# Sum passes of a four-layer GNN: the last rounds in five steps per body, self-loop products after the table

## The edit

In the second and third tail a body now passes in five steps: relu and transposes (with addition and statistics) one step later than its columns are final, norm in the next, transposes back and relu in the next, table product in the next, and evacuation and store in the next. In each step VectorE adds the quad ahead of the statistics of the body, where it had the statistics first. The self-loop products leave all tails: they run in a loop of their own after the tail, on `acc` (in the second tail the finished hidden state is written to `acc` for that), double-buffered in two PSUM banks; VectorE waits for the last of them before the next pass's first round. The gathers do not wait for them.

```diff
-        STEPS = SLOT_QUADS + 3
+        STEPS = NBODY + LAG + 5
...
-                    nc.tensor.matmul(loop_ps(i), w_loop[1][:, :], flat_of(hid_t, i), start=True,
-                                     stop=True).then_inc(w["multiplied_loop"], 1)
...
-                    nc.scalar.activation(acc[:, cols_of(i)], loop_ps(i), ACT.Identity,
-                                         bias=bias_loop[1][:, 0:1]).then_inc(w["looped"], 1)
...
+                def pe_loops(pe, n, weights):
+                    if n == 2:
+                        pe.wait_ge(c2["emptied_act"], NB)
+                        pe.wait_ge(c2["emptied_dve"], NB)
+                    else:
+                        pe.wait_ge(w["hidden"], nth(n, NBODY))
+                    for i in range(NBODY):
+                        if n == 2:
+                            pe.wait_ge(loop["ready"], i + 1)
+                        if n > 2 or i >= 2:
+                            pe.wait_ge(loop["emptied"], (n - 2) * NBODY + i - 1)
+                        moving = flat_of(y, i) if n == 2 else acc[:, cols_of(i)]
+                        nc.tensor.matmul(loop_ps(i), weights[:, :], moving, start=True,
+                                         stop=True).then_inc(loop["multiplied"], 1)
+
+                def act_loop_in(act, i):
+                    if i >= 2:
+                        act.wait_ge(loop["multiplied"], i - 1)
+                    nc.scalar.activation(flat_of(y, i), acc[:, cols_of(i)], ACT.Relu).then_inc(loop["ready"], 1)
+
+                def act_loop_out(act, n, i, bias):
+                    act.wait_ge(loop["multiplied"], (n - 2) * NBODY + i + 1)
+                    nc.scalar.activation(acc[:, cols_of(i)], loop_ps(i), ACT.Identity,
+                                         bias=bias[:, 0:1]).then_inc(loop["emptied"], 1)
...
+                def dve_loops(dve, n):
+                    dve.wait_ge(loop["emptied"], (n - 1) * NBODY)
...
+                    if n == 3:
+                        nc.scalar.activation(acc[:, cols_of(i)], hps(i), ACT.Relu).then_inc(w["hidden"], 1)
+                        return
...
-                        pe.wait_ge(w["looped"], i)
-                        last = nc.tensor.matmul(loop_ps(i), w_self[:, :], flat_of(hid_t, i), start=True, stop=True)
...
+                def at(s, lag):
+                    return LAG + lag <= s < LAG + lag + NBODY
+
                 def pe_tail(pe, n):
                     for s in range(STEPS):
-                        if LAG + 2 <= s:
-                            pe_back(pe, n, s - LAG - 2)
+                        if at(s, 3):
+                            pe_back(pe, n, s - LAG - 3)
                         if s < SLOT_QUADS:
                             pe_quad(pe, n - 1, LAST, s)
-                        if LAG <= s < LAG + NBODY:
-                            pe_turn(pe, n, s - LAG)
-                        if LAG + 2 <= s:
-                            pe_table(pe, n, s - LAG - 2)
+                        if at(s, 1):
+                            pe_turn(pe, n, s - LAG - 1)
+                        if at(s, 4):
+                            pe_table(pe, n, s - LAG - 4)
 
                 def act_tail(act, n):
-                    for s in range(STEPS):
-                        if LAG + 2 <= s:
-                            act_hidden(act, n, s - LAG - 2)
-                        if LAG + 1 <= s < LAG + 1 + NBODY:
-                            act_root(act, n, s - LAG - 1)
-                            act_norm(act, n, s - LAG - 1)
-                        if LAG <= s < LAG + NBODY:
-                            act_finish(act, n, s - LAG)
-                        if LAG + 2 <= s:
-                            act_loop(act, n, s - LAG - 2)
+                    for s in range(STEPS + 1):
+                        if at(s, 1):
+                            act_finish(act, n, s - LAG - 1)
+                        if n == 4 and at(s, 5):
+                            act_gat(act, s - LAG - 5)
+                        if at(s, 3):
+                            act_hidden(act, n, s - LAG - 3)
+                        if at(s, 2):
+                            act_root(act, n, s - LAG - 2)
+                            act_norm(act, n, s - LAG - 2)
 
                 def dve_tail(dve, n):
                     dve_build(dve, n - 1, LAST, 0)
-                    for s in range(STEPS):
-                        if LAG + 1 <= s < LAG + 1 + NBODY:
-                            dve_stats(dve, n, s - LAG - 1)
+                    for s in range(STEPS + 1):
+                        if n == 3 and at(s, 5):
+                            dve_typ(dve, s - LAG - 5)
                         if s + 1 < SLOT_QUADS:
                             dve_build(dve, n - 1, LAST, s + 1)
-                        if LAG + 1 <= s < LAG + 1 + NBODY:
-                            dve_scale(dve, n, s - LAG - 1)
+                        if at(s, 2):
+                            dve_scale(dve, n, s - LAG - 2)
                         if s < SLOT_QUADS:
                             dve_add(dve, n - 1, LAST, s)
-                        if n == 3 and LAG + 2 <= s:
-                            dve_typ(dve, s - LAG - 2)
+                        if at(s, 1):
+                            dve_stats(dve, n, s - LAG - 1)
...
                         pe_rounds(pe, 1)
                         pe_wide_tail(pe)
+                        pe_loops(pe, 2, w_loop[1])
                         pe_rounds(pe, 2)
                         pe_tail(pe, 3)
+                        pe_loops(pe, 3, w_self)
```

More of the change, by code:

```diff
@@ L692, in sum_block @@
                 hps = lambda i: ps[:, 3, 0:blocks_of(i) * P]
-                loop_ps = lambda i: ps[:, 4, 0:blocks_of(i) * P]
+                loop_ps = lambda i: ps[:, 4 - i % 2, 0:blocks_of(i) * P]
                 counted = sem("counted")
@@ L697, in sum_block @@
                     "finished", "turned", "added", "stat", "var", "root", "scaled", "normed", "back", "hidden",
-                    "looped", "multiplied", "emptied", "split")}
+                    "multiplied", "emptied", "split")}
+                loop = {nm: sem(f"s_loop_{nm}") for nm in ("ready", "multiplied", "emptied")}
                 c2 = {nm: sem(f"s2_{nm}") for nm in
-                      ("hidden", "looped", "multiplied_loop", "multiplied", "emptied_act", "emptied_dve")}
+                      ("hidden", "multiplied", "emptied_act", "emptied_dve")}
                 def nth(n, i):
@@ L796, in act_wide @@
                     w = c2
-                    act.wait_ge(w["multiplied_loop"], i + 1)
-                    act.wait_ge(w["hidden"], i + 1)
-                    nc.scalar.activation(acc[:, cols_of(i)], loop_ps(i), ACT.Identity,
-                                         bias=bias_loop[1][:, 0:1]).then_inc(w["looped"], 1)
                     for k in range(blocks_of(i)):
@@ L824, in sp_wide, with act_loops @@
                         sp.dma_start(tab_of[2][:, m, :], stage[:, k, :]).then_inc(stored_of[2][k], 16)
+                def pe_loops(pe, n, weights):
[20 more added lines that the diff above has]
+                                         bias=bias[:, 0:1]).then_inc(loop["emptied"], 1)
+                def act_loops(act, n, bias):
+                    for i in range(NBODY + 1):
+                        if n == 2 and i < NBODY:
+                            act_loop_in(act, i)
+                        if i >= 1:
+                            act_loop_out(act, n, i - 1, bias)
+                def dve_loops(dve, n):
+                    dve.wait_ge(loop["emptied"], (n - 1) * NBODY)
                 width_of = {3: KT * D, 4: W3}
@@ L906, in pe_table @@
                         for k in range(blocks_of(i)):
-                            nc.tensor.matmul(typ_ps(i, k // 2)[:, k % 2 * KT * D:(k % 2 + 1) * KT * D],
-                                             hid_t[:, i % 2, k, :], w_typ[:, :], start=True, stop=True)
-                        pe.wait_ge(w["looped"], i)
-                        last = nc.tensor.matmul(loop_ps(i), w_self[:, :], flat_of(hid_t, i), start=True, stop=True)
+                            m = i * BODY + k
+                            last = nc.tensor.matmul(typ_ps(i, k // 2)[:, k % 2 * KT * D:(k % 2 + 1) * KT * D],
+                                                    acc[:, m * P:(m + 1) * P], w_typ[:, :], start=True, stop=True)
                     else:
@@ L917, in pe_table, with act_gat @@
                     last.then_inc(w["multiplied"], 1)
-                def act_loop(act, n, i):
+                def act_gat(act, i):
+                    n = 4
                     act.wait_ge(w["multiplied"], nth(n, i + 1))
[L921 to L928, removed]
+                    if i >= 2:
+                        act.wait_ge(stored_of[n][i % 2], 16 * (i // 2))
+                    nc.scalar.copy(ad_f[:, i * BODY:i * BODY + blocks_of(i), :], gat_ps(i)[:, :, W3:W3 + H])
+                    nc.scalar.copy(slot_of(n, i), gat_ps(i)[:, :, 0:W3]).then_inc(w["emptied"], 1)
```

(14 more changed lines are left out.)

## The computation

```python
h = relu(layernorm(x)); x = x + gat0(h)
# relational layer, 8 edge types, twice in a row:
#   agg[dst] += (h @ W[type])[src];  h = relu(agg + h @ SW + b)
h = relu(layernorm(x)); x = x + relational(relational(h))
# typed layer, 2 edge types:
#   agg[dst] += (h @ W[type].T + b_type)[src]; out = relu(agg + h @ W_self.T + b_self)
h = relu(layernorm(x)); x = x + typed(h)
h = relu(layernorm(x)); x = x + gat3(h)
```

## The kernel as it stood

| what | us |
|---|---|
| profiled execution, its own time | 5936.51 |
| its span | 5934.7 |
| GpSimd busy | 4027.1 (68%) |
| PE busy / VectorE busy / ScalarE busy | 2918.0 / 2943.1 / 811.8 |
| first tail: last gather of the pass issued, first of the next | 2438.87, 2508.39 |
| second tail: the same | 3547.57, 3658.70 |
| third tail: the same | 4697.89, 4751.97 |
| second tail: first, second, third and last relu of a body (L838) | 3503.85, 3511.12, 3518.10, 3642.22 |
| third tail: relus (L838) of four bodies in a row | 4705.66, 4712.47, 4719.27, 4726.81 |
| third tail: last copy to the store (L928) begins | 4748.50 |

### Its profile

The page is one execution under the profiler, slowest core; times in us unless marked ns, Lnnn a source line. Parts: engine busy times, 40 slices in busy tenths (PEclk is TensorE's granted clock), DMA queues, the critical chain, the costliest instruction groups (busy, mean ns, idle before and its releaser), DMA issues. The chain is left out here.

```text
span 5934.7 us, 75067 instructions
## 1 busy us (share of the span) xinstructions
PE 2918.0 (49%) x15242; PEld 2368.4 (40%) x15243; DVE 2943.1 (50%) x10441; ACT 811.8 (14%) x1671; POOL 4027.1 (68%) x4170
## 2 busy tenths in 40 slices
PE   4666666675333333833333344333333545555556
PEld 2444445443333333433333333333333434444445
DVE  4677777763333333433333333333333446666666
ACT  3222222221000000200000011000000222222220
POOL 3777777704777777477777762777777577777772
PEclk7777777787555555855555567555555555555555
DMA  3222222223222222522222221222222211111111
GB/s 91 55 54 53 54 54 54 52 92 118 54 53 53 54 53 53 206 53 53 53 53 53 53 60 52 53 53 53 53 53 53 47 31 30 29 30 29 30 29 32
DMA packets 266670, 332.15 MB, mean 56 GB/s; under 512 B 155083, under 2 KB 184907, under 8 KB 266379
## 3 DMA queue, kind: packets, MB, share of 16 engines
q0 software_dynamic: 133120, 249.04, 17.8%
q1 hardware_dynamic: 133274, 80.63, 4.5%
HBM read 259.44 MB, written 67.79 MB: 55 GB/s over the span
## 5 line engine op out<-in xcount | busy, mean ns | idle before, releaser
L617 POOL DMA_INDIRECT rows<-tab_rel,idx_slot x1664 | 1573.6, 946 | 792.3 <-issue 789.0
L617 POOL DMA_INDIRECT rows<-tab_gat,idx_slot x1664 | 1658.6, 997 | 641.4 <-issue 572.7
L722 PE MATMUL ps<-s_mat,rows 128*128 128x128 f32 x4992 | 1152.1, 422 | 1891.7 <-DMA rows<-tab_rel,idx_slot 1235.1
L722 PEld LDWEIGHTS ps<-s_mat,rows 128*128 128x128 f32 x4992 | 1068.0, 324 | 1979.6 <-issue 1921.2
L736 DVE TENSOR_TENSOR acc<-acc,ps 128x128 f32 x2496 | 720.8, 289 | 1918.3 <-PE ps L722 1636.7
L617 POOL DMA_INDIRECT rows<-tab_typ,idx_slot x832 | 786.8, 946 | 363.5 <-issue 362.0
L1416 PE MATMUL ps<-s_mat,g_weighted 128*128 128x128 f32 x3328 | 712.5, 381 | 240.1 <-DVE s_mat L637 201.1
L1416 PEld LDWEIGHTS ps<-s_mat,g_weighted 128*128 128x128 f32 x3328 | 615.2, 277 | 319.3 <-issue 231.1
L1389 DVE TENSOR_TENSOR acc<-acc,ps 128x128 f32 x1664 | 476.2, 286 | 123.6 <-PE ps L1420 20.7
L1334 ACT ACTIVATE g_dist<-ps,neg_p 128x512 f32<-128x512 f32 x416 | 285.9, 687 | 1469.1 <-PE ps L1279 1436.9
L729 DVE TENSOR_TENSOR s_mat<-ps,dst_rel 128x512 f32<-128x512 f32 x624 | 424.4, 684 | 56.9 <-issue 56.6
(11 more groups left out here) (184 smaller groups left out, 2382.8 us busy)
## 6 DMA issues: line engine op xcount, KB each, us to landing
rows<-tab_gat,idx_slot POOLq DMA_INDIRECT x1664
rows<-tab_rel,idx_slot POOLq DMA_INDIRECT x1664
tab_rel<-p_stage SPq DMA_DIRECT2D x50, 512.0 KB
tab_rel<-s_stage SPq DMA_DIRECT2D x50, 512.0 KB, 3.0
rows<-tab_typ,idx_slot POOLq DMA_INDIRECT x832
tab_typ<-s_stage SPq DMA_DIRECT2D x12, 512.0 KB, 2.9
g_dtm_i<-in_dst_row SPq DMA_DIRECT2D x52, 65.0 KB, 2.2
idx_slot<-idx_src SPq DMA_DIRECT2D x208, 4.0 KB, 1.7
```

The lines of the kernel that those rows point to most:

```text
L617: nc.gpsimd.indirect_dma_start(out=rows[:, j, 0:width], out_offset=None, in_=table[:, :], in_offset=bass.IndirectOffsetOnAxis(ap=idx_slot[ ...
L722: last = nc.tensor.matmul(ps[:, j % 2, k * P:(k + 1) * P], rows[:, j * QT + k, 0:D], s_mat[:, j % 2, k, :], start=True, stop=True)
```

## Forecast, written ahead of the run

Each pass's gathers wait for the stored table, so tail cuts come off the total: 5924.6 less 48 (second tail), 11 (first) and 8 (third) gives 5858, called 5860 us for a little left uncaught; range 5844 to 5884.

## On the chip

Faster: a run takes 1.6% less time than it did.

The changed kernel takes 5828.84 us (median of 4 runs, 5826.08 to 5830.51) against 5923.57 us before (4 runs): a ratio of 0.9836, 95% interval 0.9824 to 0.9848.

The account below looks back on a forecast made before the run.

Parts of the forecast that it names:

- The relu waits for the add of the same step; PE and VectorE wait for each other.: Second tail: PE idles 6.0 us a step for a relu that waits for VectorE's add; VectorE waits for PE; relus 13.0 us apart.
- the five steps as such: Second tail: with five steps the relu waits for the previous step's add, so both engines run at once, about 7.1 us a step.
- The second tail gives 48 us.: Second tail: counted from the first relu, restart comes at 3610 instead of 3658.7, giving back 48 us.
- The 7.1: Second tail: VectorE becomes the limit, with 5.8 us of work and gaps, about 7.1 us a step.
- the light steps: Second tail, from the first relu: five light steps of 5.5 us, counted as 27 us.
- The third tail gives 8 us: steps of 6 save 14, two more steps cost 6.: Third tail: from 6.8 us a step, steps of 6 save about 14 us, two more steps cost 6: 8 us.
- The first tail gives 11 us.: First tail: bound by PE, 13.9 us of it self-loop products; overlapped starts count, so 11 us gained.
- The self-loop products in their own loop cost next to nothing.: Behind the first two tails: about 21 and 18 us, beside last stores and first gathered rows; the remainder is caught up.
- the product's departure: Second tail: the self-loop product leaves PE, named beside the five steps in the 48 us gain; no size of its own.
- The strongest way to the other side: Whole kernel: nothing overlapped, added steps cost 10 us per tail, self-loop phases delay passes 39 us: about 5973 us; slower 0.03.
- its first part: Second and third tail: the new order still waits across engines once per step, so nothing is overlapped.

## Looking back

### Why the prediction was right in its direction and in the wait it named, and too small in two sizes

**The cause of the gain.** The next pass's gathers wait for the whole table, so the time came out of the three gaps in which GpSimd has no gathers: 12.7, 65.0 and 20.0 us, 97.7 in all, against 95 us measured. The 85 us of the second and third tail come from two things together: the relu and its transposes stand one step behind the add that makes the body final, and the order on the engines is new, with the relu ahead of the norm on ScalarE and the statistics right behind the add on VectorE. With the relu (and what follows it) put back into its add's step and last in ScalarE's list, the kernel took 5885.0 us, 56 us more, and the gaps grew by 31.1 and 21.8 us. With everything shifted by a step but the old order kept it took 5929.7 against 5935.6 us before, with gaps of 106.5 and 48.6 us. The same three steps with the new order, and the self-loop products behind the tail, took 5826.4 us, with gaps of 41.4 and 32.1 us. So the shift alone gives next to nothing, and without it the third tail gains nothing and the second only a part. Of the order, the place of the statistics was changed alone: ahead of the add they cost 2.6 us in the second tail and 12.0 in the third. The place of the evacuation does not matter: the kernel of 5826.4 us had it last in VectorE's step. The place of the relu was never changed alone, so that it carries the rest is argued, from the chain in the next paragraph.

**"The relu waits for the add of the same step; PE and VectorE wait for each other."** Right: PE waited 51.1 us in nine steps for the relu before, 0.3 us after; VectorE waited 49.3 us for PE before, 1.3 us after. The step fell from 12.4 us in the mean to 6.3. The prediction gave the credit to the five steps as such, and that step of it failed: with transposes back, table, evacuation and store put together in one step again, three steps in all, the kernel took 5826.4 us, and with the shift alone it gained 0.1%. Every engine takes its instructions in order, so a relu behind a norm in ScalarE's list inherits all that the norm waits for, whatever its own semaphore says. In the kernel with the shift alone the norm waited for statistics, these for the evacuation, that for the table, and the table's product for the relu's transposes: 11.4 us round. The Trainium skill, in "Trainium Architecture — The Big Picture", section "Inside one NeuronCore", says that each engine has its own instruction stream and meets the others only through semaphores; the trace of the shifted kernel agrees: there the relu begins as the norm's last instruction ends (3566.49; the norm's four run from 3564.93 for 1.65 us) with no wait printed for the add.

**"The second tail gives 48 us."** This is the term of the prediction that was most mis-sized: it was 65.0. VectorE was rightly named as the limit, but its step was put at 7.1 us and is 6.4. The 7.1 came from the 18.21 us of VectorE work in a 40 us window, counted as 5.8 us a step. That window was not cut at steps: it held four bodies' statistics and only three adds. A window cut at relus gives 15.89/3 = 5.3 us; with the prediction's own 1.3 us of gaps that would have been 6.6. The count from the first relu to the restart was 106 us and is 89.8. Of the 16.2 us, 7.0 lie in the light steps, in which VectorE has nothing to evacuate yet: the forecast counted five of them, 27 us, but there are four between the first relu and the first step with an evacuation, and they took 20.0 us (the first five relus lie 2.05, 7.94, 4.95 and 5.09 us apart, the pace of the gathered rows, 5.0 us a quad). So about 5.5 us were a step that is not there. The next seven took 44.1 us instead of 50, the end 25.7 instead of 29.

**"The third tail gives 8 us: steps of 6 save 14, two more steps cost 6."** It gave 20.0, and both terms were mis-sized. Most steps are 5.31 us long; 24.59 us in 40 us at 6.8 us a step is 4.2 us of work, and the gaps of the other tail would have made it 5.5, but the forecast took a round 6. The twelve steps between first and last relu fell from 85.8 to 62.4 us, 23.4 us; the end, from the last relu to the restart, grew from 11.9 to 15.1 us, so the two more steps cost 3.2 us.

**"The first tail gives 11 us."** Nearly right: 12.7 us, and 12.8 us in the kernel where the self-loop products were moved and nothing else. PE was full before and is full after (40.00 of 40 us in both), so it gets back nearly what it no longer does, 13.9 us of products in the whole tail. (In the kernel with the five steps alone that gap was 66.5 us against 68.6 before, with no change to that tail; the 2 us are not explained.)

**"The self-loop products in their own loop cost next to nothing."** Right, and they were shorter than the 21 and 18 us forecast. After the second tail the products run for 12.0 us and the loop ends at 3583.7 us, before the first rows arrive at 3587.8. After the first tail the loop runs from 2488.9 to 2505.1 us; the first rows are due at about 2504.3 (an estimate: 11.5 us after the restart, as before the change), so it ends about a microsecond late, and the pass is as long as before. The prediction's picture of the second tail had the product's departure as part of the gain; it is hardly any: with the five steps and the products left in the tails the second gap is 45.6 us against 45.2. Moved alone, with the old steps and the old order, it gave 13.2 us there.

**The strongest way to the other side** (still one wait per step, 5973 us) did not come; the kernel with the shift alone shows that its first part was a real danger: without the new order the engines still wait for each other once per step. The rest of it, the delay of the next pass by the self-loop products, did not show in any run.

What was not tried: the new order alone, with the relu in the step of its add, in a tail of three steps. With only the self-loop products moved the second gap is 97.0 us; with four steps, the new places of evacuation and statistics and the relu last on ScalarE it is 76.3 us. How these 21 us divide between order and steps is therefore open.

### What to carry to other kernels

When several in-order engines pass work round in a loop and none is full, add one step of distance at the wait that ends last, and look at what stands ahead of that instruction in its own engine's list: distance without the order gained 0.1% here, both together 1.4%, and more distance elsewhere nothing. To forecast the new step, count the steps from the program, take the fullest engine's work between two like instructions, not in a round window, and add the gaps that its dense stretches already show. Work that a busy engine does beside the critical chain is worth moving where that engine is full: 12.7 us in the tail where PE was full, 0.4 us in the second tail, where it was not, once the engines no longer waited for each other. While they did, the same product stood on the chain between them and moving it gave 13.2 us there.

### What the runs showed of the hardware

With the shorter waits PE was also granted more clock, which the forecast did not count. In the second tail the granted clock rose from 0.77 to 0.92 and in the third from 0.70 to 0.79. The eight table products of a body took 3.62 us in seven of ten full steps before (2.9 in the others), and take 1.96 us in six of nine after (2.8 to 3.8 in the others). One of each:

```profile
3556.82 3.62 PE L907 MATMUL ps<-w_typ,s_hid_t 128*128 128x256 f32 x8
```

```profile
3535.74 1.96 PE L942 MATMUL ps<-w_typ,acc 128*128 128x256 f32 x8 [0.99 <-DVE s_stage L967]
```

The first comes 1.1 us of transposes after PE had stood idle for 5.65 us, the second after 0.99 us of idle time: 452 and 245 ns a product, near the ratio of the two levels, 1.2 and 2.4 GHz. One pair is not a rule: after 1.94 us of idle time one body's products took 3.62 us in the changed kernel, after 2.20 us another's took 1.97. The Trainium skill, in "TensorE: Matmul & The Clock Gate", section "Part 1: The HAM clock gate", has it that the clock is throttled by default and that activity releases it; the trace agrees as far as the clock is higher in both tails where PE stands idle less. As VectorE sets the step now, no run shows that the faster clock brought time of its own. Before, the products lay on the chain: the steps in which they took 2.9 us were 11.5 to 11.7 us long, the others 12.2 to 13.1.

VectorE's dense stretches are not without gaps: 5.2 us of work take 6.4 us, and the four adds of a quad, 0.29 us each, take 1.55 us. What a step has beyond its work was 1.2 us in the second tail (32.19/5 - 26.15/5) and 1.0 us in the third (37.50/7 - 30.43/7), about half of it in front of the first add (0.64 us in the step shown, waiting for no other engine). It was so nearly the same in both tails that a forecast can give it a term of its own.
